# Recurrent block's mixes scaled in place in PSUM, without the SBUF temporary

**Trace summary.** One profiled execution on the slowest core, in us unless ns is written; L12 is line 12 of the kernel. 1 busy time (PEld: TensorE's weight loads), 2 busy tenths in 40 slices (PEclk: granted clock), 3 DMA queues, 4 the chain that ended last, 5 costly groups with the idle time before them and its releaser, 6 DMA issues. The chain is left out here.

```text
span 2976.9 us, 52186 instructions
## 1 busy us (share of the span) xinstructions
PE 2682.2 (90%) x18488; PEld 2227.6 (75%) x18488; DVE 1609.7 (54%) x3218; ACT 1329.6 (45%) x4012; POOL 939.9 (32%) x902
## 2 busy tenths in 40 slices
PE   5777766999999999997999788999999999999969
PEld 3655655777777777765777677898998899999858
DVE  4889885454544545444666445544445544444444
ACT  1222221555555555553655434444444444444434
POOL 2334332444444444343455202221212322121110
PEclk9889886999999999998999898999999999999989
DMA  5121121000000000001000123000000000000021
GB/s 199 52 70 43 50 71 43 22 8 7 9 6 9 8 9 8 9 5 38 28 28 30 49 69 101 15 22 8 29 8 22 14 17 22 8 15 1 15 80 49
DMA packets 67530, 96.49 MB, mean 32 GB/s; under 512 B 8976, under 2 KB 52768, under 8 KB 66208
## 3 DMA queue, kind: packets, MB, share of 16 engines
q1 hardware_dynamic: 66032, 84.40, 9.4%
q0 software_dynamic: 1328, 9.96, 0.9%
HBM read 79.67 MB, written 14.68 MB: 32 GB/s over the span
## 5 line engine op out<-in xcount | busy, mean ns | idle before, releaser
L1121 POOL TENSOR_TENSOR l_prob<-l_prob,l_rinv 128x512 f32<-128x512 f32 x256 | 263.8, 1042 | 456.1 <-DVE l_rinv L1054 456.1
L1174 ACT ACTIVATE l_prob<-l_S,l_negmax 128x256 f32<-128x256 f32 x512 | 236.0, 473 | 126.9 <-DVE l_negmax L1050 123.1
L2389 ACT ACTIVATE l_k<-l_J,columns 128x512 f32<-128x512 f32 x128 | 88.1, 688 | 355.7 <-PE l_J L1990 355.5
L2256 DVE TENSOR_TENSOR l_att_lo<-l_C,l_att_hi 128x512 fp32r<-128x512 f32 x128 | 88.6, 692 | 261.4 <-ACT l_att_hi L2410 261.4
L2403 ACT ACTIVATE l_prob<-l_S,l_negmax 128x129 f32<-128x129 f32 x512 | 181.6, 368 | 88.9 <-DVE l_negmax L2241 81.3
L932 PE MATMUL l_J<-l_z,region 128*128 128x128 f32 x1024 | 212.7, 290 | 8.0 <-DMA l_u<-ctx_dram 8.0
L2328 POOL TENSOR_TENSOR l_learned<-l_prob,l_rinv 128x4 f32<-128x4 f32 x128 | 26.3, 205 | 613.0 <-DVE l_rinv L2252 610.5
L1060 DVE COPY l_probT<-l_T 128x512 f32<-128x512 f32 x128 | 88.6, 692 | 214.1 <-PE l_C L972 206.7
L933 PE MATMUL l_J<-l_u,region 128*128 128x128 f32 x1024 | 199.5, 277 | 0.0
L2236 DVE TENSOR_SCALAR l_q<-l_J,l_bqs 128x512 f32<-128x512 f32 x128 | 95.7, 748 | 164.2 <-PE l_J L1990 164.2
L1478 POOL TENSOR_TENSOR l_prob<-l_prob,l_rinv 128x512 f32<-128x512 f32 x128 | 133.1, 1041 | 162.4 <-DVE l_rinv L1434 160.3
(11 more groups left out here) (310 smaller groups left out, 7702.9 us busy)
## 6 DMA issues: line engine op xcount, KB each, us to landing
region<-v_dram SPq DMA_DIRECT2D x32, 512.0 KB, 4.9
hidden<-l_out SPq DMA_DIRECT2D x32, 128.0 KB, 1.7
region<-l_wq_dram POOLq DMA_DIRECT2D x2, 1536.0 KB, 10.9
region<-l_wi_dram POOLq DMA_DIRECT2D x2, 1536.0 KB, 14.1
l_x<-x_dram SPq DMA_DIRECT2D x8, 256.0 KB
v_dram<-l_v SPq DMA_DIRECT2D x16, 128.0 KB, 1.9
l_x_again<-x_dram SPq DMA_DIRECT2D x8, 256.0 KB
hidden<-l_out SPq DMA_DIRECT2D x8, 256.0 KB, 5.6
```

The costliest lines, as they stand in the source:

```text
L1121: pool.tensor_tensor(pr, pr, rinv[:, n, :].unsqueeze(2).broadcast_to([P, 2, L]), ALU.mult).then_inc(prob_ready, 1)
L1174: last = act.activation(prob[:, n % 4, it, :], S[n % 2][:, it, :], ACT.Exp, bias=negmax[:, n, it:it + 1], accum_out=rowsum[:, n, it:it + 1])
```

**Starting point.**

| what | value |
| --- | --- |
| median of 3 runs | 2978.64 us (2974.67 to 2978.75) |
| profiled execution, its time | 2978.72 us |
| its span | 2976.9 us |
| TensorE busy over the span | 2682.2 us (90%) |
| VectorE busy over the span | 1609.7 us (54%) |
| VectorE busy, 40 to 440 us | between 32.34 and 38.81 us in each stretch of 40 us |
| TensorE busy, 40 to 440 us | between 25.26 and 33.22 us in each stretch of 40 us |
| GpSimd busy, 40 to 440 us | between 12.17 and 17.38 us in each stretch of 40 us |

**Task.**

```python
xa = _ln(x, ln1_w, ln1_b)
sx = jnp.concatenate([state[:, 1:2] - xa[:, :1], xa[:, :-1] - xa[:, 1:]], axis=1)
xxx = jnp.tanh((xa + sx * maa_x) @ maa_w1).reshape(b, l, 5, DM)
xxx = jnp.einsum('blfd,fde->blfe', xxx, maa_w2)
xm = xa[:, :, None] + sx[:, :, None] * (maa_stack + xxx)
xk, xw, xv, xr, xg = (xm[:, :, j] for j in range(5))
```

**Modification.** mix_tmp is given up. The two scalar_tensor_tensor instructions of a mix write their result back over the product in its PSUM bank, and the addition reads its first operand from that bank. The bank is thus released by the addition (xm_ready) and not by the scaling; TensorE's `take` waits for that count where the bank's last user was a mix. The wait of each mix for the addition of the mix before it, which protected mix_tmp, is gone. The number of instructions that compute, their shapes and their order are the same.

```diff
-        mix_a, mix_b, mix_tmp = sb("mix_a", [P, N]), sb("mix_b", [32, N]), sb("mix_tmp", [P, KT, N])
+        mix_a, mix_b = sb("mix_a", [P, N]), sb("mix_b", [32, N])
...
-        used = {name: sem(name + "_used") for names in USES for name in names}
+        used = {name: sem(name + "_used") for names in USES for name in names if not name.startswith("m2")}
...
-        mix_ready, xm_ready = sem("mix_ready"), sem("xm_ready")
+        mix_ready, xm_ready, mix_scaled = sem("mix_ready"), sem("xm_ready"), sem("mix_scaled")
...
-                pe.wait_ge(used[names[j - 1]], once(i, 1 if j else 0))
+                last = names[j - 1]
+                if j and last.startswith("m2"):
+                    pe.wait_ge(xm_ready, per_batch(i, 5, ORDER.index(last[2:]) + 1))
+                else:
+                    pe.wait_ge(used[last], once(i, 1 if j else 0))
...
-            for name in ("m2v", "m2k", "m2w", "m2r", "m2g", "gm", "gr", "wo", "kvp", "gp"):
+            for name in ("gm", "gr", "wo", "kvp", "gp"):
...
                 dve.wait_ge(ready["m2" + name], once(i))
-                if n:
-                    dve.wait_ge(xm_ready, per_batch(i, 5, n))
+                product = at["m2" + name]
                 for hf in range(KT):
-                    last = dve.scalar_tensor_tensor(mix_tmp[:, hf, :], at["m2" + name][:, hf * N:(hf + 1) * N], col(f"stack{f}")[:, hf:hf + 1],
-                                                    sx[:, hf, :], ALU.add, ALU.mult)
-                last.then_inc(used["m2" + name], 1)
-                dve.wait_ge(used["m2" + name], once(i, 1))
-                dve.tensor_tensor(xm[:, f].rearrange("p k (g t) -> p k g t", g=G), mix_tmp[:].rearrange("p k (g t) -> p k g t", g=G), xa[:, :, :, 1:P + 1], ALU.add)\
+                    half = product[:, hf * N:(hf + 1) * N]
+                    last = dve.scalar_tensor_tensor(half, half, col(f"stack{f}")[:, hf:hf + 1], sx[:, hf, :], ALU.add, ALU.mult)
+                last.then_inc(mix_scaled, 1)
+                dve.wait_ge(mix_scaled, per_batch(i, 5, n + 1))
+                dve.tensor_tensor(xm[:, f].rearrange("p k (g t) -> p k g t", g=G), product[:].rearrange("p (k g t) -> p k g t", k=KT, g=G), xa[:, :, :, 1:P + 1], ALU.add)\
                     .then_inc(xm_ready, 1)
```

**Estimate beforehand.** The prediction took VectorE to set the pace in L0. It put 1.5 us on k and 0.5 us each on w and g, 2.5 us a turn, about 16 us over six to seven turns: 2963 us, range 2948 to 2974 us.

**After the run.** New time over old: 0.996, so close to no change.

The changed kernel took 2965.70 us (median of 5 runs, 2961.05 to 2967.74) against 2978.55 us before (5 runs, 2974.67 to 2978.75): 12.85 us less. The ratio is 0.996, with a 95% interval of 0.9945 to 0.9974.

The account below looks back on a forecast made before the run.

Parts of the forecast that it names:

- all additions would take about 0.69 us, 34 us less VectorE time: L0's 40 mix additions on VectorE: reading PSUM, each takes about 0.69 us; 40 x 0.86 = 34 us less busy time.
- the scaling would cost what it did and the later release of the banks nothing: Mix scaling, now writing PSUM: about the same cost; later bank release free, since nearly all next users await that addition.
- what follows a freed addition is often held up by the same product: Scan steps and normalisation behind freed additions: still held by GpSimd's product; behind the 2.80 us addition only about 0.5 us won.
- The rival, that they take it all: Scans and normalisations take up the whole stall, GpSimd's products gate VectorE as before: 2977 us; no separate chance given.
- a turn wins 1.5 us on the k mix, 0.5 us on w and nothing on v and r: Mixes in each L0 turn: k, followed by PSUM work, wins its whole stall, 1.5 us; w 0.5; v, r nothing.
- a turn wins 0.5 us on the g mix: The g mix in each L0 turn: its freed addition was put at 0.5 us won.
- the sum of 16 us: Total gain claimed: 2.5 us in a turn from k, w and g, over six to seven turns, about 16 us.
- VectorE sets the pace: L0, 160 to 200 us: VectorE busy 38.81 of 40 us, against 33.22 for TensorE and 12.61 for GpSimd.

**Why the prediction was right, and where it missed.**

The main cause: before the change three of the five additions of a turn (those of the k, w and g mixes, in each of the seven turns that have a scan beside the mixes), each with both operands in SBUF, started beside a GpSimd product and waited until it ended. With one operand in PSUM they no longer wait; the mean of all 40 additions fell from 1548 to 691 ns. With GpSimd's products cut to the first of their eight rows in both kernels, which leaves out part of the scan's computation, the change was worth 3.1 us (2883.89 against 2880.83) instead of 12.85. Two kernels kept the additions in SBUF; the kernel before took 2977.09 us beside them. With the addition written as a scalar_tensor_tensor its mean stayed at 1549 ns and the time at 2974.61 us (ratio 0.9991, 0.9981 to 1.0). With the temporary and its wait gone, but the scaling written to xm in SBUF, the time was 2975.44 us (0.9993, 0.9984 to 1.0003).

- That all additions would take about 0.69 us, 34 us less VectorE time: right. 40 additions took 27.6 us instead of 61.9, which is 34.3 us less. The prediction took it from the subtraction of the group mean, which has an operand in PSUM and a mean of 689 ns. Its mean alone would not show that it ever met a product, but the trace does: four of its eight instances started while one ran, and each took 0.69 us.
- That the scaling would cost what it did and the later release of the banks nothing: right as far as can be measured. The scaling went from 472 to 479 ns. In the waits of TensorE after, only one short line has a mix's addition ahead of a product that does not read it (the second product of the decay):

```profile
PE l_B L367 <- DVE l_xm L506: 0.7, 1, 0.7
```

- That what follows a freed addition is often held up by the same product: right. The normalisations took back 8.4 us and the scan steps 7.1 us, 15.5 of the 34.3 us. The rival, that they take it all, was thus nearly half true.
- That a turn wins 1.5 us on the k mix, 0.5 us on w and nothing on v and r: right, with w somewhat more than put. From the start of v's addition to the start of g's it took 20.0 us before and 17.8 us after in each of the six full turns, and 18.5 us with k alone in PSUM: 1.5 us from k, 0.7 us from w. Over the seven turns this stretch lost 14.2 us. With k alone in PSUM the kernel was 9.4 us faster (2965.85 against 2975.27 us, 5.4 to 12.2); with v and r alone it was not faster (2977.13 us, ratio 1.0011).
- That a turn wins 0.5 us on the g mix: this step missed, and with it the sum of 16 us against 12.85 measured. In the turn of the timelines, from g's addition to the step behind the scan it took 5.11 us before and 4.44 us after, but these 0.67 us do not reach the end of the turn: from g's addition to v's of the next turn, six stretches together, it took 216.9 us before and 217.9 us after. The next turn's scan does not wait for VectorE there. It needs the products k times v, which need v spread by two transfers through DRAM, and the DMA queue issues those only behind a load (L236) that waits for the receptance (rr, a gate of the channel mix) to leave its bank. The receptance does not need g's addition. From rr's start on ScalarE to the first product on GpSimd it takes 206.76 - 196.32 = 10.44 us before and 198.66 - 187.87 = 10.79 us after, in the timelines of the two kernels:

```profile
196.32 0.60 ACT L780 ACTIVATE l_rr<-l_B 128x512 f32<-128x512 f32 x1 [0.47 <-PE l_B L308]
...
197.08 0.40 SPq L236 DMA_DIRECT2D l_x_again<-x_dram  x1
...
199.57 0.99 SPq L251 DMA_DIRECT2D v_dram<-l_v  x2
...
202.23 1.32 SPq L260 DMA_DIRECT2D region<-v_dram  x2
...
206.76 2.34 POOL L664 TENSOR_TENSOR region<-region,l_k 128x1024 f32<-128x1024 f32 x1 [4.07 <-DMA region<-v_dram]
```

```profile
187.87 0.60 ACT L783 ACTIVATE l_rr<-l_B 128x512 f32<-128x512 f32 x1 [0.47 <-PE l_B L312]
...
188.62 0.40 SPq L236 DMA_DIRECT2D l_x_again<-x_dram  x1
...
191.11 0.99 SPq L251 DMA_DIRECT2D v_dram<-l_v  x2
...
193.77 1.32 SPq L260 DMA_DIRECT2D region<-v_dram  x2
...
198.66 2.34 POOL L667 TENSOR_TENSOR region<-region,l_k 128x1024 f32<-128x1024 f32 x1 [4.89 <-DMA region<-v_dram]
```

  What k and w win comes ahead of rr and moves this whole chain forward; what g wins comes behind it and turns into idle time: GpSimd's wait for these transfers grew from 22.0 to 28.1 us over L0. The stretch behind g's addition varied between 35.6 and 37.7 us over the last five of its six turns before the change, so what is left between 14.2 and 12.85 us is not resolved. g alone in PSUM was not run, so this part rests on the two traces.
- That VectorE sets the pace: true for the stretch ahead of rr, too strong for the whole turn. The busy time of VectorE in L0 fell by 21.9 us and its idle time grew by 9.3 us, above all ahead of the gate, the final product and the normalisations.

The hold agrees with the Trainium skill, page "SBUF — State Buffer", section "SBUF: two separate sides", which says of a VectorE instruction with two SBUF inputs and a GpSimd instruction that reads SBUF that the one that starts first keeps the shared ports for all of its time and "the other fully blocks". Here an addition that started 0.10 us behind a product of 2.35 us took 2.80 us, about the rest of the product and its own 0.69 us.

**What to carry to other kernels.**

Where VectorE and GpSimd work side by side, compare the longest and the shortest run of one VectorE instruction. Where the long one ends with a GpSimd instruction, part of it may be a wait that the profile counts as busy, as 34.3 of the 61.9 us of additions were here. An operand that already lies in PSUM can be left there; the additions here then ran through in 0.69 us. What comes off the end is not the sum of the stalls: look at what stands behind each of them, and at the work or the transfer from which the next round of the loop really starts.

**What the runs showed of the hardware.**

- The hold reaches VectorE instructions with a single tensor as input too, but not all. Beside a GpSimd product the normalisation (tensor_scalar, two instructions) took 2.74 us instead of 0.72, while bn_stats, which also reads SBUF alone, kept its 0.75 us. In the kernel with the addition written as a scalar_tensor_tensor, both stand beside one product that ends at 89.01 us: bn_stats and bn_aggr run through, and the small tensor_scalar behind them, 0.17 us elsewhere, ends with the product:

```profile
86.66 2.35 POOL L672 TENSOR_TENSOR region<-region,l_r 128x1024 f32<-128x1024 f32 x1 [4.97 <-DVE region L531]
87.09 0.75 DVE L455 BATCH_NORM_STATS2 l_stats<-l_x 128x6 f32<-128x256 f32 x2
87.99 0.25 DVE L461 BATCH_NORM_AGGREGATE l_mv<-l_stats 128x2 f32<-128x6 f32 x2
88.27 0.76 DVE L463 TENSOR_SCALAR l_ve<-l_mv 128x2 f32<-128x2 f32 x1
```

- PSUM as the operand has next to no price here: 691 ns for the addition from PSUM, 0.69 us for the one from SBUF where nothing holds it, and 479 against 472 ns for the scaling that writes its own bank.
- The hold takes more of VectorE than this change gave back. With GpSimd's products cut to the first of eight rows in the kernel before, L0's scan steps fell from 136.2 to 103.2 us of busy time and its normalisations from 25.9 to 12.0 us. How much of that would come off the end was not measured: the 2883.89 us of that kernel also hold the shorter products themselves.
